# Another order of the first instructions in a fused linear-attention and mixture-of-experts kernel

**Profile.** One profiled execution on the slowest core, in us unless ns is written; L12 is line 12 of the kernel. 1 busy time (PEld: TensorE's weight loads), 2 busy tenths in 40 slices (PEclk: granted clock), 3 DMA queues, 4 the chain that ended last, 5 costly groups with the idle time before them and its releaser, 6 DMA issues.

```text
span 405.2 us, 9678 instructions
## 1 busy us (share of the span) xinstructions
PE 357.1 (88%) x2624; PEld 317.9 (78%) x2624; DVE 319.5 (79%) x1647; ACT 303.7 (75%) x682; POOL 226.7 (56%) x251
## 2 busy tenths in 40 slices
PE   3899999999999999997869599999899999999800
PEld 3678888888888878897859599988899999978600
DVE  3667999999988999887768466665599999999940
ACT  3588888888888878886787388475689999887710
POOL 5000355555555545555647777777533757777771
PEclk9999999999999999998999899999999999999965
DMA  7396511111111115512152856335688654111110
GB/s 285 111 304 225 145 60 54 54 54 58 57 54 55 53 61 122 136 40 81 61 188 65 231 171 172 107 107 143 216 250 266 170 147 119 55 54 53 39 40 0
DMA packets 39970, 47.25 MB, mean 117 GB/s; under 512 B 5667, under 2 KB 35238, under 8 KB 39664
## 3 DMA queue, kind: packets, MB, share of 16 engines
q1 hardware_dynamic: 32272, 28.80, 25.1%
q0 software_dynamic: 7648, 17.85, 12.6%
HBM read 26.18 MB, written 20.84 MB: 116 GB/s over the span
## 4 chain that ended last, share of the span: by engine, by line
PE 38%; DVE 32%; ACT 13%; issue 8%; POOL 4%; DMA 2%; POOLq 0%; SPq 0%; ACTq 0%; DVEq 0%
PE bank L1583 9%; PE bank L1782 8%; PE bank L1546 4%; PE bank L1590 3%; DVE attn L1057 2%; DVE idx L1031 2%; PE bank L1689 2%; ACT w_s L906 2%; DVE resid L978 2%; PE bank L1567 2%; DVE zrec L1054 2%; ACT q_sq L736 2%; DVE k_sq_lo L1093 2%; DVE w_s L1454 2%; ACT q_sq_hi L738 2%
## 5 line engine op out<-in xcount | busy, mean ns | idle before, releaser
L648 POOL DMA_INDIRECT lower_rows<-rows_now x64 | 67.7, 1058 | 63.2 <-ACT rows_now L715 40.9
L690 POOL DMA_INDIRECT out<-w_s,to_token x70 | 68.5, 978 | 37.0 <-ACT w_s L906 20.8
L1583 PE MATMUL bank<-blk_xT_hi,xT_hi 128*128 128x256 f32 x208 | 63.5, 305 | 0.7 <-DVE blk_xT_lo L949 0.5
L1782 PE MATMUL bank<-w_s,hidden 128*128 x416 | 56.8, 280 | 8.0 <-DVE blk_in L1374 4.1
L846 ACT ACTIVATE silu_g<-bank 128x512 f32<-128x512 f32 (+1 forms) x88 | 44.6, 507 | 24.8 <-PE bank L1590 14.6
L1782 PEld LDWEIGHTS bank<-w_s,hidden 128*128 128x128 f32 x416 | 51.3, 194 | 10.4 <-issue 10.1
L1583 PE MATMUL bank<-blk_xT_hi,xT_lo 128*128 128x256 f32 x208 | 58.9, 283 | 0.0
L1583 PE MATMUL bank<-blk_xT_lo,xT_hi 128*128 128x256 f32 x208 | 58.8, 283 | 0.0
L1364 DVE TENSOR_TENSOR hidden<-silu_g,bank 128x512 f32<-128x512 f32 x52 | 35.7, 686 | 21.2 <-PE bank L1583 12.5
L668 POOL DMA_INDIRECT upper_rows<-x_all x40 | 38.7, 967 | 12.2 <-issue 10.1
L641 POOL TENSOR_TENSOR rstd<-var_eps,minus_half 128x4 f32<-128x4 f32 x16 | 17.0, 1064 | 46.6 <-DVE var_eps L967 42.7
(11 more groups left out here) (270 smaller groups left out, 1015.4 us busy)
## 6 DMA issues: line engine op xcount, KB each, us to landing
x_in<-in_x SPq DMA_DIRECT2D x16, 256.0 KB, 2.8
x_all<-in_x SPq DMA_DIRECT2D x16, 256.0 KB, 5.9
blk_in<-upper_rows SPq DMA_DIRECT2D x13, 260.0 KB, 6.0
x_all<-upper_rows SPq DMA_DIRECT2D x13, 260.0 KB, 4.0
w_s<-in_w SPq DMA_DIRECT2D x1, 2048.0 KB, 9.6
blk_in<-lower_rows SPq DMA_DIRECT2D x14, 132.0 KB, 4.0
x_all<-upper_rows SPq DMA_DIRECT2D x14, 130.0 KB, 2.2
upper_rows<-fill_upper SPq DMA_DIRECT2D x13, 130.0 KB, 3.8
```

The lines of the kernel that those rows point to most:

```text
L648: pool.indirect_dma_start(out=lower_rows[:, :], out_offset=bass.IndirectOffsetOnAxis(ap=rows_now[:, d % 2, t, SLOT_NOW:SLOT_NOW + 1].bitca ...
L690: pool.indirect_dma_start(out=out_rows_v[:, :], out_offset=bass.IndirectOffsetOnAxis(ap=to_token[:, s:s + 1], axis=0), in_=out_rows[:, s % ...
L1583: mm = nc.tensor.matmul(B[bank][:, c * PAIR:(c + 1) * PAIR], weights[:, p, cols], rows[:, p, :], start=(n == 0), stop=(n == 2))
L1782: mm = nc.tensor.matmul(B[y_bank(J)][:, h * P:(h + 1) * P], lhsT, w2_s[:, bass.ds(e, 1), c, :].rearrange("p a d -> p (a d)"), start=(c == ...
```

**Starting point.**

- median of 3 runs: 407.83 us (407.46 to 408.13)
- the profiled execution: 406.89 us
- its span in the trace: 405.2 us
- TensorE matmuls busy: 357.1 us (88%)
- VectorE busy: 319.5 us (79%)
- ScalarE busy: 303.7 us (75%)
- GpSimd busy: 226.7 us (56%)
- busy in the first 10 us: PE, DVE, ACT, POOL: 3.58, 3.53, 3.36, 5.85 us

**Reference program.**

```python
# attention: 16 heads of 8
q, k, v = (split_heads(x @ W.T + b) for W, b in ((Wq, bq), (Wk, bk), (Wv, bv)))
feature = lambda t: exp(einsum('bhnd,dm->bhnm', t / sqrt(8), R) - 0.5 * sum((t / sqrt(8))**2))
q_prime, k_prime = feature(q), feature(k)
kv  = einsum('bhnd,bhne->bhde', k_prime, v)
z   = 1.0 / (sum(q_prime, -1) + 1e-08)
out = einsum('bhnd,bhde,bhn->bhne', q_prime, kv, z) @ Wo.T + bo
x   = layernorm(x + out)
# experts
probs = softmax(x @ router_w.T);  weights, indices = top_k(probs, 2);  weights /= sum(weights) + 1e-6
y   = sum over the 2 chosen experts of weight * (silu(x @ w13_gate) * (x @ w13_up)) @ w2
x   = layernorm(x + y)
```

**Patch.**

- GpSimd writes `head_mask` first, and the other memsets and counters after the masks; the memsets of `bias_row` and `bias_split` come after the counters; the memsets of the stand-in rows wait until VectorE has written the first `xT_lo`.
- VectorE starts when the masks stand (`c_pool` 6, not 8), makes the mask constants and `blk_r` first, and then the copies of the counters. `CONSTANTS`, the count of its constants, becomes 9 since `blk_r` is now among them.
- VectorE computes the `proj_lo` parts ahead of its three copies from `B[6]`.
- TensorE waits for `c_dve` 4, not for all constants, ahead of the folding products. The two products of the router fold move from ahead of turn 0 to between its query and key projections, and the wait for the folded projections QR and KR to ahead of the projection that reads them.

```diff
--- before.py
+++ after.py
@@ -49,7 +49,7 @@
 GT = 4
 GROUPS = TOKENS // (GT * P)
 TILES = TOKENS // P
-CONSTANTS = 8
+CONSTANTS = 9
 PAYLOAD = 4
 SLOT, W_LOWER, TOKEN, W_UPPER = range(DIM, DIM + PAYLOAD)
 ROW = DIM + PAYLOAD
@@ -596,9 +596,21 @@
         @block.gpsimd
         def _(pool):
 
+            nc.gpsimd.memset(head_mask[:, :, :], 1.0).then_inc(c_pool, 1)
             nc.gpsimd.memset(ident[:, :], 0.0).then_inc(c_pool, 1)
             nc.gpsimd.memset(before[:, :], 1.0).then_inc(c_pool, 1)
-            nc.gpsimd.memset(head_mask[:, :, :], 1.0).then_inc(c_pool, 1)
+            pool.wait_ge(c_pool, 3)
+            nc.gpsimd.affine_select(out=head_mask[:, :, :], in_=head_mask[:, :, :], compare_op=ALU.is_ge, fill=0.0,
+                                    base=0, pattern=[[-HEAD_DIM, HEADS], [0, HEAD_DIM]],
+                                    channel_multiplier=1).then_inc(c_pool, 1)
+            nc.gpsimd.affine_select(out=ident[:, :], in_=ident[:, :], compare_op=ALU.not_equal, fill=1.0,
+                                    base=0, pattern=[[-1, P]], channel_multiplier=1).then_inc(c_pool, 1)
+            pool.wait_ge(c_pool, 5)
+            nc.gpsimd.affine_select(out=head_mask[:, :, :], in_=head_mask[:, :, :], compare_op=ALU.is_ge, fill=0.0,
+                                    base=HEAD_DIM - 1, pattern=[[HEAD_DIM, HEADS], [0, HEAD_DIM]],
+                                    channel_multiplier=-1).then_inc(c_pool, 1)
+            nc.gpsimd.affine_select(out=before[:, :], in_=before[:, :], compare_op=ALU.is_gt, fill=0.0,
+                                    base=0, pattern=[[1, P]], channel_multiplier=-1).then_inc(c_pool, 1)
             nc.gpsimd.memset(ones_b[:, :], 1.0)
             nc.gpsimd.memset(minus_half[:, :], -0.5)
             nc.gpsimd.memset(done_f[:, :], 0.0)
@@ -609,28 +621,17 @@
             nc.gpsimd.memset(limit2[:, 0, :], float(PAIRS))
             nc.gpsimd.memset(limit2[:, 1, :], float(LATE_PAIRS))
             nc.gpsimd.memset(ones8[:, :], 1.0)
-            nc.gpsimd.memset(bias_split[:, :, :, :], 0.0)
-            nc.gpsimd.memset(bias_row[:, :, :], 0.0)
-            pool.wait_ge(c_pool, 3)
-            nc.gpsimd.affine_select(out=ident[:, :], in_=ident[:, :], compare_op=ALU.not_equal, fill=1.0,
-                                    base=0, pattern=[[-1, P]], channel_multiplier=1).then_inc(c_pool, 1)
-            nc.gpsimd.affine_select(out=before[:, :], in_=before[:, :], compare_op=ALU.is_gt, fill=0.0,
-                                    base=0, pattern=[[1, P]], channel_multiplier=-1).then_inc(c_pool, 1)
-            nc.gpsimd.affine_select(out=head_mask[:, :, :], in_=head_mask[:, :, :], compare_op=ALU.is_ge, fill=0.0,
-                                    base=0, pattern=[[-HEAD_DIM, HEADS], [0, HEAD_DIM]],
-                                    channel_multiplier=1).then_inc(c_pool, 1)
-            pool.wait_ge(c_pool, 6)
-            nc.gpsimd.affine_select(out=head_mask[:, :, :], in_=head_mask[:, :, :], compare_op=ALU.is_ge, fill=0.0,
-                                    base=HEAD_DIM - 1, pattern=[[HEAD_DIM, HEADS], [0, HEAD_DIM]],
-                                    channel_multiplier=-1).then_inc(c_pool, 1)
             nc.gpsimd.iota(iota_ei[:, :], [[1, EXPERTS]], 0, 0)
             nc.gpsimd.iota(tok_i[:, :], [[SEQ, BATCHES], [1, 2]], 0, 2)
             nc.gpsimd.iota(region_i[:, :, :], [[0, VISITS], [REGION, EXPERTS]], 0, 0)
             nc.gpsimd.iota(blk_i[:, :], [[1, PAIRS]], 0, 0).then_inc(c_pool, 1)
-
+            nc.gpsimd.memset(bias_row[:, :, :], 0.0)
+            nc.gpsimd.memset(bias_split[:, :, :, :], 0.0).then_inc(c_pool, 1)
+
+            pool.wait_ge(dv_xT, 1)
             nc.gpsimd.memset(fill_lower[:, :, :], 0.0).then_inc(c_pool, 1)
             nc.gpsimd.memset(fill_upper[:, :], 0.0).then_inc(c_pool, 1)
-            pool.wait_ge(c_pool, 10)
+            pool.wait_ge(c_pool, 11)
             nc.gpsimd.iota(fill_lower[:, :, SLOT:SLOT + 1].bitcast(I32), [[P, FILLS]], LOWER_ROWS, 1).then_inc(fill_rows_ready, 1)
             nc.gpsimd.iota(fill_upper[:, TOKEN:TOKEN + 1].bitcast(I32), [[0, 1]], TOKENS, 0).then_inc(fill_rows_ready, 1)
 
@@ -923,9 +924,16 @@
         @block.vector
         def _(dve):
 
-            dve.wait_ge(c_pool, 8)
+            dve.wait_ge(c_pool, 6)
             hm = head_mask[:, :, :].rearrange("p h d -> p (h d)")
             nc.vector.tensor_scalar(neg_half_sum[:, :], hm, -0.5 / HEAD_DIM, None, ALU.mult).then_inc(c_dve, 1)
+            nc.vector.tensor_copy(kv_den[:, 0, DIM:DIM + HEADS], head_mask[:, :, 0]).then_inc(c_dve, 1)
+            nc.vector.tensor_copy(kv_den[:, 1, DIM:DIM + HEADS], head_mask[:, :, 0]).then_inc(c_dve, 1)
+            nc.vector.tensor_scalar(center[:, :], ident[:, :], 1.0 / DIM, None, ALU.subtract).then_inc(c_fold, 1)
+            dve.wait_ge(fold_in, 16)
+            nc.vector.scalar_tensor_tensor(blk_r[:, :], r_s[:, :], float(HEAD_DIM) ** -0.5, hm,
+                                           ALU.mult, ALU.mult).then_inc(c_dve, 1)
+            dve.wait_ge(c_pool, 9)
             nc.vector.tensor_copy(iota_e[:, :], iota_ei[:, :]).then_inc(c_dve, 1)
             nc.vector.tensor_copy(region_f[:, :], region_i[:, 0, :]).then_inc(c_dve, 1)
             nc.vector.tensor_copy(blk_f[:, :], blk_i[:, :]).then_inc(c_dve, 1)
@@ -935,12 +943,6 @@
             nc.vector.tensor_scalar(first_single[:, :], blk_i[:, 0:SINGLES // 2], 2.0, None, ALU.mult)
             nc.vector.tensor_copy(starts2[:, 0, :], region_i[:, 0, :]).then_inc(c_dve, 1)
             nc.vector.tensor_copy(place[:, 0, GT, :], region_i[:, :, :].rearrange("p v e -> p (v e)")).then_inc(c_dve, 1)
-            nc.vector.tensor_copy(kv_den[:, 0, DIM:DIM + HEADS], head_mask[:, :, 0]).then_inc(c_dve, 1)
-            nc.vector.tensor_copy(kv_den[:, 1, DIM:DIM + HEADS], head_mask[:, :, 0]).then_inc(c_dve, 1)
-            nc.vector.tensor_scalar(center[:, :], ident[:, :], 1.0 / DIM, None, ALU.subtract).then_inc(c_fold, 1)
-            dve.wait_ge(fold_in, 16)
-            nc.vector.scalar_tensor_tensor(blk_r[:, :], r_s[:, :], float(HEAD_DIM) ** -0.5, hm,
-                                           ALU.mult, ALU.mult).then_inc(c_dve, 1)
 
             def xT_copy(v, j):
 
@@ -1317,10 +1319,6 @@
 
             turn(-1, 1)
 
-            dve.wait_ge(pe_fold, 1)
-            nc.vector.tensor_copy(wv_ext[:, DIM:WIDE], B[6][:, 0:EXPERTS])
-            nc.vector.tensor_copy(wo_rows[:, :], B[6][:, P:2 * P])
-            nc.vector.tensor_copy(bo_cols[:, :], B[6][:, 2 * P:3 * P]).then_inc(c_fold, 1)
             dve.wait_ge(c_act, 1)
             nc.vector.tensor_tensor(proj_lo[:, Q:K + 1, :], rest_s[:, 0:2 * DIM].rearrange("p (n d) -> p n d", n=2),
                                     proj_hi[:, Q:K + 1, :].bitcast(F32), ALU.subtract).then_inc(c_dve, 1)
@@ -1329,6 +1327,10 @@
                                     ALU.subtract).then_inc(c_dve, 1)
             nc.vector.tensor_tensor(proj_lo[:, KR, :], B[5][:, 0:P], proj_hi[:, KR, :].bitcast(F32),
                                     ALU.subtract).then_inc(c_dve, 1)
+            dve.wait_ge(pe_fold, 1)
+            nc.vector.tensor_copy(wv_ext[:, DIM:WIDE], B[6][:, 0:EXPERTS])
+            nc.vector.tensor_copy(wo_rows[:, :], B[6][:, P:2 * P])
+            nc.vector.tensor_copy(bo_cols[:, :], B[6][:, 2 * P:3 * P]).then_inc(c_fold, 1)
 
             nc.vector.tensor_copy(bias_row[0:1, V_BIAS, 0:DIM], bv_s[0:1, :])
             nc.vector.tensor_copy(bias_row[0:1, O_BIAS, 0:DIM], bo_s[0:1, :])
@@ -1638,16 +1640,27 @@
                     mm = nc.tensor.transpose(B[3][:, t * P:(t + 1) * P], k_feat[:, t * P:(t + 1) * P], ident[:, :])
                 mm.then_inc(pe_kT, 1)
 
+            def fold_router_rows():
+                pe.wait_ge(c_fold, 2)
+                nc.tensor.matmul(B[6][:, 3 * P:3 * P + EXPERTS], wo_rows[:, :], wv_ext[:, DIM:WIDE], start=True, stop=True)
+                nc.tensor.matmul(B[6][:, 3 * P + EXPERTS:3 * P + 2 * EXPERTS], bo_cols[:, :], wv_ext[:, DIM:WIDE],
+                                 start=True, stop=True).then_inc(pe_fold, 1)
+
             def queries_keys(a, par):
                 pe.wait_ge(dv_xT, a + 1)
                 if not first(a):
                     pe.wait_ge(ac_fq, a)
                 project(1, par, Q).then_inc(pe_q, 1)
+                if first(a):
+                    fold_router_rows()
                 if not first(a):
                     pe.wait_ge(ac_fk, a)
                 project(2, par, K).then_inc(pe_k, 1)
 
             def queries_and_values(a, par):
+                if first(a):
+                    pe.wait_ge(c_act, 5)
+                    pe.wait_ge(c_dve, CONSTANTS + 3)
                 pe.wait_ge(ac_sq, 2 * a + 1)
                 project(1, par, QR, stop=False)
                 pe.wait_ge(dv_q2, a + 1)
@@ -1732,10 +1745,10 @@
                 keys_back(a)
                 attention_back(b, 4)
 
-            pe.wait_ge(c_pool, 4)
+            pe.wait_ge(c_pool, 5)
```

(10 more changed lines are left out.)

**Predicted.** In the first 16 us no engine is full and a chain of waits sets the time. The query projection comes 3.9 us earlier, 1.6 to 1.9 stays; 1.8 us off 407.83 gives 406.0 us, range 404.7 to 407.4.

**Effect.** New time over old: 0.9955, so close to no change.

Over 22 runs of each, the kernel after takes 405.01 us (median, 402.08 to 407.50) and the kernel before 406.44 us (405.07 to 409.46). The ratio is 0.9955 with a 95% interval of 0.9935 to 0.9975: faster by 0.45%, or 1.8 us of 406.44 (1.0 to 2.6 us by the interval; the two medians lie 1.4 us apart). The profiled execution of after took 404.30 us, with a span of 402.6 us.

A forecast was written before the change was run, and what follows sets the result against it.

The forecast's parts named there:

- the sum of the prediction: Whole kernel: 1.8 us saved at the beginning, taken to stay to the end; faster given 0.76.
- What bound the beginning: First 16 us: VectorE's first instruction waits for GpSimd's masks, counters and memset; first fold product at 4.8 instead of 7.50 us.
- The query projection: First query projection on TensorE: starts at about 8.0 us instead of 11.86, 3.9 us earlier.
- How much of it stays: First low part of query squares: behind router pair and bias chain, at 13.1 to 13.4 us against 14.97, saving 1.6 to 1.9.
- Through to the end: Turns after the first: they depend on one another and shift as a whole, so 1.8 us stays to the end.
- the step that x loads shift with their turns: Later turns: the same turns issue the x loads, so these shift too and 1.8 us is kept.
- The level: Time before, from which the saving is taken: 407.83 us, giving 406.0 us after.
- The rival: Moved memset holds up VectorE's two subtractions (1.6 us), later turns wait worse around scatters: about 408.9 us; slower given 0.07.

**Why the sum of the prediction held and its level did not.**

The main cause of the gain: VectorE makes the masked R matrix (`blk_r`) as soon as its weights land, at 4.19 us instead of 7.17, because GpSimd writes the masks first and VectorE no longer copies counters ahead of it. With this part of the change alone the kernel took 0.9941 of the time before (0.9917 to 0.9965); the whole change takes 0.9955 (0.9935 to 0.9975). No run separates GpSimd's order from VectorE's. In what follows, the second weights are `rest_s`, the router pair is the two products of the router fold, and the low part is `q_sq_lo`, the rest of the first group's query squares, which VectorE makes.

- **What bound the beginning.** The prediction said that VectorE's first instruction was held by GpSimd, first by the masks and counters and then by the stand-in memset, and that this set the start of the fold products. Right: the first of them started at 4.70 us (forecast 4.8, before 7.50). When the stand-in memset was put early again, a cast of VectorE that ran into it took 1.83 us, while `blk_r`, made ahead of it, lost nothing. The traces agree here with the Trainium skill, "SBUF — State Buffer", section "Who interferes with whom": a copy, cast or `tensor_scalar` of VectorE in a two-port mode waits for a GpSimd instruction that holds the shared pair.
- **The query projection.** Forecast at 8.0 us, measured 7.96, 3.9 us earlier than before.
- **How much of it stays.** The prediction took only 1.6 to 1.9 of these 3.9 us, since VectorE's splitting of the biases can start only behind the router pair and the low part of the query squares is queued behind it. That was the decisive step and it held: the low part started 1.90 us earlier (14.97 to 13.07). With 1.15 us of that chain left out, the next group's transposes came 1.16 us earlier, counted from the second weights, so the chain does bind. One reading was incomplete: the prediction took 3.1 us from the end of the router pair, which it put at 11.86 us (it is 12.00), as the length of the bias chain. Before the change the low part also waited for ScalarE's rounded squares, which stood at 14.94 us, 0.07 behind the chain. The two ended together, so the figure held without the prediction having said why.
- **Which parts earn it.** The prediction did not separate them. Computing the low parts of the projection weights ahead of the copies, and putting the router pair between the projections, buys an earlier query projection, but the low part of the squares must then still wait for the bias chain: alone these two gave 0.9998 (0.9976 to 1.0019), with the low part of the squares 0.14 us later than before, and beside the early masks they cost 0.3 us there, as they hold back the router pair and with it the bias chain. The delay that GpSimd's stand-in memset was given is worth nothing at this place either: without it the low part came 6.06 us behind the second weights, with it 6.07.
- **Through to the end.** The prediction let later turns shift as a whole. With the beginning held back by 17.3 us the last attention group started 17.3 us later and the whole time grew by 17.5 over that of the kernel after. But the step that x loads shift with their turns missed by 0.3 us: 2.00 us at group 2 became 1.71 at group 3, since that group's x load, which stands behind thirteen residual loads and the expert weights, took 9.2 us. Issued ahead of seven of them and of the expert weights it landed in 2.9 us, and the distance from group 2 to group 3 went back from 10.16 to 9.87 us. The load stood as far back before the change, landed in 8.8 us and made no wait; over the traces it took 8.5 to 9.3 us. So this 0.3 us comes and goes between executions.
- **The level, which is the step that failed.** The sum of 1.8 us met the measured 0.45% (0.0045 x 406.44 = 1.8 us). That it did so to a tenth is in part luck: the interval is 1.0 to 2.6 us, and in the pair of traces the lead was 1.67 us at the last attention group, 4.19 at the first product of the experts and 2.6 at the end. The term that was wrong is the time before. The sum was taken off a median of three runs, 407.83 us, and gave 406.0. Over 22 runs the kernel before takes 406.44 us and the kernel after 405.01. Three runs that lie within 0.7 us of each other looked like a firm level, but runs of the same kernel spread from 405.07 to 409.46; the error of the level, 1.4 us, was nearly as large as the effect. The profiled execution, 406.89 us, already lay below all three. The other nineteen runs have a median of 406.34 us; whether the first three were high by chance or by the conditions in which they ran stays open. Against 406.44 us a time of 406.0 is a gain of 0.4 us, a quarter of what was measured.
- **The rival.** The prediction put a case against itself at 408.9 us, a time for which it gave no sum: the moved memset would hold up VectorE's subtractions, and later turns would fall into a worse order around the scatters. The first half did not come true: the subtraction at 7.43 us ran inside the memset (6.81 to 8.45) in 0.43 us, beside 0.42 before. By the same section of the Trainium skill, an instruction with two SBUF inputs meets only a GpSimd instruction that reads SBUF, not one that only writes it; the trace agrees. The second half is not seen in the times as a whole, but the trace of the kernel after does have a wait of 1.72 us for the second set of scatters, at 296 us, that the kernel before did not have. It stands in the traces of three of eight kernels, and no run shows that the change makes it more frequent.

**What to carry to other kernels.**

When an instruction moves 4 us earlier, look for the next thing that the same consumer waits for on another engine: here a chain of small VectorE instructions, queued ahead of the one on the path, kept half of the gain (1.9 us of 3.9 came through), and moving its source later to start the matmuls earlier was a loss of 0.3 us. In a beginning that runs once, make first what the first matmul needs, in the order of the chain, and keep the copies that only later stages read behind it. For effects below half a per cent, test the parts by their position in the trace against a common event (here the landing of the second weights) and take the level from many runs.

**What the runs showed that was not expected.**

The beginning itself differs by up to 2 us between executions of the same instructions, as much as the change is worth. One part is the second weights' load: its first product started at 6.62, 6.65, 7.00, 7.48 and 7.54 us in five traces in which the chain behind it was waiting. The other is TensorE's clock. The profile's granted clock is 1.00 throughout the first 20 us, yet matmuls of 512 columns follow each other every 0.43 us at first, which is the 1.2 GHz level, and later every 0.23 us, the level of 2.4. In the kernel after the step came at about 11.5 us, after TensorE had been at work since 7.0; it stayed up through an idle stretch of 1.39 us. In a run of the kernel after in which only the x load of group 3 was issued earlier, TensorE was at work from 7.54 us to 13.53 all at the lower level, idled for 0.82 us, and the next products still ran at the lower level. TensorE's timeline of that run:

```profile
14.35 0.80 PE L1671 MATMUL bank<-q_sq_hi,neg_half_sum 128*128 128x512 f32 x1 [0.82 <-DVE q_sq_lo L1094]
14.94 0.63 PE L1672 MATMUL bank<-q_sq_lo,neg_half_sum 128*128 128x512 f32 x1
15.37 0.68 PE L1636 MATMUL bank<-bias_split,ones_b 128*128 128x272 bf16 x2
15.84 2.02 PE L1679 MATMUL bank<-wv_ext,xT 128*128 128x136 f32 x8
```

TensorE's timeline of the kernel after, from the second of the same products on:

```profile
14.15 0.40 PE L1668 MATMUL bank<-q_sq_lo,neg_half_sum 128*128 128x512 f32 x1
14.38 0.41 PE L1632 MATMUL bank<-bias_split,ones_b 128*128 128x272 bf16 x2
14.63 1.09 PE L1675 MATMUL bank<-wv_ext,xT 128*128 128x136 f32 x8
```

From the squares product to the next group's transposes it took 4.38 us (14.35 to 18.73) against 2.78 (13.81 to 16.59). A run of the kernel after without the delay of the stand-in memsets had also been at the lower level up to 13.46 us, paused 0.83 us at the same place, and came out of it at the higher level (its squares product at 14.29 us, the transposes 2.77 us later). These rows do not settle what decides it. The difference of 1.6 us (4.38 - 2.78) stands at group 1, and since a shift of the beginning went through to the end, it should move the whole kernel as much. It is one source of the spread of single times, 402.08 to 407.50 us; how large its share is, no run shows.
